# First weights in four parts around the halves of x, x normalised by halves, a later wait for the identity

**Profiler page.** One profiled execution on the slowest core, in us unless ns is written; L12 is line 12 of the kernel. 1 busy time (PEld: TensorE's weight loads), 2 busy tenths in 40 slices (PEclk: granted clock), 3 DMA queues, 4 the chain that ended last, 5 costly groups with the idle time before them and its releaser, 6 DMA issues.

```text
span 1091.5 us, 21391 instructions
## 1 busy us (share of the span) xinstructions
PE 1006.2 (92%) x7492; PEld 840.4 (77%) x7492; DVE 712.1 (65%) x1438; ACT 453.7 (42%) x1365; POOL 395.2 (36%) x446
## 2 busy tenths in 40 slices
PE   3999999999999999977878999987999999987997
PEld 3888888888888888866767888875777777765885
DVE  5577676767676767647996334342357777787984
ACT  2544343434343434344413443433334544443552
POOL 3165454545454545427734342530000000101331
PEclk9999999999999999997888999996579999998997
DMA  9210000000000000002020000000000000000000
GB/s 376 90 81 2 1 1 0 0 0 0 0 0 0 0 0 0 0 1 70 13 53 1 1 0 0 0 0 1 1 1 2 1 0 0 0 1 1 20 19 39
DMA packets 5384, 21.14 MB, mean 19 GB/s; under 512 B 1848, under 2 KB 2112, under 8 KB 4384
## 3 DMA queue, kind: packets, MB, share of 16 engines
q1 hardware_dynamic: 4224, 18.51, 4.5%
q0 software_dynamic: 544, 1.44, 0.5%
q10 hardware_dynamic: 576, 0.66, 0.2%
HBM read 18.51 MB, written 2.10 MB: 19 GB/s over the span
## 4 chain that ended last, share of the span: by engine, by line
PE 60%; issue 16%; DVE 12%; POOL 5%; ACT 4%; DMA 1%; ACTq 0%; POOLq 0%; DVEq 0%
PE ps L452 7%; PE ps L748 6%; PE ps L454 5%; PE ps L453 5%; PE ps L587 5%; POOL hT_lo L1767 4%; PE ps L522 4%; PE ps L539 3%; PE ps L761 3%; PE ps L568 2%; PE ps L776 2%; DVE arena L1258 2%; PE ps L553 2%; PE ps L826 1%; PE ps L742 1%
## 5 line engine op out<-in xcount | busy, mean ns | idle before, releaser
L1686 POOL TENSOR_TENSOR arena<-arena 96x256 f32<-96x256 f32 x256 | 208.9, 835 | 214.7 <-DVE arena L1258 214.6
L943 ACT ACTIVATE arena<-ps,arena 128x128 f32<-128x128 f32 x256 | 90.4, 365 | 198.6 <-DVE arena L1268 190.8
L1257 DVE TENSOR_TENSOR arena<-ps,rope_c 96x512 f32<-96x512 f32 x128 | 87.8, 686 | 128.3 <-PE ps L454 128.2
L452 PE MATMUL ps<-xn_lo,wc_hi 128*96 (+1 forms) x512 | 154.1, 301 | 1.0 <-ACTq L316 0.9
L919 ACT ACTIVATE arena<-ps 128x256 f32<-128x256 f32 (+2 forms) x260 | 110.0, 479 | 106.1 <-PE ps L553 44.7
L454 PE MATMUL ps<-xn_hi,wc_hi 128*96 (+1 forms) x512 | 143.4, 280 | 0.0
L453 PE MATMUL ps<-xn_hi,wc_lo 128*96 (+1 forms) x512 | 143.0, 279 | 0.0
L1767 POOL TENSOR_TENSOR hT_lo<-arena,hT_hi 128x512 fp32r<-128x512 f32 x64 | 83.7, 1330 | 111.4 <-ACT hT_hi L1054 111.3
L1112 ACT ACTIVATE late<-ps,arena 128x128 f32<-128x128 f32 x256 | 73.0, 368 | 103.9 <-DVE arena L1484 103.9
L452 PEld LDWEIGHTS ps<-xn_lo,wc_hi 128*96 128x96 f32 x512 | 82.3, 161 | 29.0 <-issue 18.5
L1384 DVE SCALAR_TENSOR_TENSOR x<-ps,arena,x 128x256 f32 (+1 forms) x128 | 53.1, 477 | 73.1 <-PE ps L454 73.0
(11 more groups left out here) (206 smaller groups left out, 2244.1 us busy)
## 6 DMA issues: line engine op xcount, KB each, us to landing
arena<-in_L_ffn_fc_w SPq DMA_DIRECT2D x2, 2048.0 KB, 9.9
x<-in_x SPq DMA_DIRECT2D x2, 1024.0 KB, 7.5
arena<-in_L_xattn_Wq SPq DMA_DIRECT2D x2, 1024.0 KB, 12.5
arena<-in_L_xattn_Wo SPq DMA_DIRECT2D x1, 2048.0 KB, 22.9
out_x<-x SPq DMA_DIRECT2D x4, 512.0 KB, 2.6
arena<-in_L_xattn_w_kc_q SPq DMA_DIRECT2D x2, 768.0 KB, 14.0
arena<-in_L_xattn_W_qr SPq DMA_DIRECT2D x1, 768.0 KB, 17.0
arena<-in_L_ffn_w_down SPq DMA_DIRECT2D x1, 704.0 KB, 4.0
```

The lines of the kernel that those rows point to most:

```text
L452: mm(o, w_hi, m_lo, start=start, stop=False)
L943: last = nc.scalar.activation(prob[:, p % 4, k, :], bank(SB + k // 2)[:, (k % 2) * P:(k % 2 + 1) * P], ACT.Exp, bias=nmax[:, p % 2, k:k + ...
L1257: V.tensor_tensor(t1[:, h, :], q, rc, ALU.mult)
L1686: last = G.tensor_tensor(roped[:, p % 2, h, lo:lo + GT], t1[:, h, lo:lo + GT], t2[:, h, other:other + GT], ALU.add)
```

**Old kernel.**

| what | value |
|---|---|
| time, median of 3 runs | 1093.22 us |
| the three runs | 1086.74, 1093.22, 1093.3 us |
| span of the profiled execution | 1091.5 us |
| mean granted TensorE clock, as a share of full speed | 0.943 |
| TensorE busy | 1006.2 us (92%) |
| VectorE busy | 712.1 us (65%) |
| ScalarE busy | 453.7 us (42%) |
| GpSimd busy | 395.2 us (36%) |

**Computes.**

```
def _layernorm(x, axis=-1, eps=1e-05):
    m = jnp.mean(x, axis=axis, keepdims=True)
    v = jnp.var(x, axis=axis, keepdims=True)
    return (x - m) / jnp.sqrt(v + eps)
...
q_hk = (hidden_q @ Wq.T).reshape(Bv, Sv, H, K)          # H = 16 heads, K = 128
q_big = jnp.einsum('bshk,hkq->bshq', q_hk, w_kc_q)      # 192 columns a head
...
x = x + _L0_xattn_ref(_layernorm(x, axis=-1), ctx_512, ...)
x = x + _L0_ffn_ref(_layernorm(x, axis=-1), ...)
x = x + _L1_xattn_ref(_layernorm(x, axis=-1), ctx_512, ...)
x = x + _L1_ffn_ref(_layernorm(x, axis=-1), ...)
```

**Modification.** The SyncE queue loads the two weights in four parts of four heads each, the first before the first half of x, the second between the halves, the others behind; each part has a semaphore. Statistics, power and normalising go by halves of x, each with its own waits; the first statistics stand on VectorE behind the low parts of four heads, the second behind the first normalising. PREP puts four heads between the two halves of x and four after them. TensorE waits for the identity, context and tables at the first transpose of x instead of at its start.

```diff
--- before.py
+++ after.py
@@ -232,7 +232,8 @@
             return ps[:, i, :].bitcast(BF16)
 
 
-        ld_x, ld_w, ld_wb, ld_c = sem("ld_x"), sem("ld_w"), sem("ld_wb"), sem("ld_c")
+        ld_x, ld_c = sem("ld_x"), sem("ld_c")
+        ld_w = [sem(f"ld_wq{q}") for q in range(4)]
         ld_f1 = sem("ld_f1")
         phase_end = sem("phase_end")
         stored = sem("stored")
@@ -364,13 +365,13 @@
 
         @block.sync
         def _(sp):
-            for half in range(2):
-                b = slice(half * NB // 2, (half + 1) * NB // 2)
-                sp.dma_start(x[:, b, :], a["x"][:, b, :]).then_inc(ld_xb if half else ld_x, 16)
-            for half, ld in enumerate((ld_w, ld_wb)):
-                h = slice(half * H0 // 2, (half + 1) * H0 // 2)
+            for part, ld in enumerate(ld_w):
+                h = slice(part * H0 // 4, (part + 1) * H0 // 4)
                 sp.dma_start(r_wq[:, h, :], a["L0_xattn_Wq"][:, h, :]).then_inc(ld, 16)
                 sp.dma_start(r_wkcq[:, h, :], a["L0_xattn_w_kc_q"][:, h, :]).then_inc(ld, 16)
+                if part < 2:
+                    b = slice(part * NB // 2, (part + 1) * NB // 2)
+                    sp.dma_start(x[:, b, :], a["x"][:, b, :]).then_inc(ld_xb if part else ld_x, 16)
             for name, dst in WEIGHTS2:
                 sp.dma_start(dst, a[name]).then_inc(ld_w2, 16)
             for name, dst in CONSTS:
@@ -399,8 +400,9 @@
 
 
 
-        PREP = ([("wc", h) for h in range(H0 // 2)] + [("x", g) for g in range(NB // 2)]
-                + [("wc", h) for h in range(H0 // 2, H0)] + [("qk", n) for n in range(H0 // 4)]
+        PREP = ([("wc", h) for h in range(H0 // 2)] + [("x", g) for g in range(NB // 4)]
+                + [("wc", h) for h in range(H0 // 2, 3 * H0 // 4)] + [("x", g) for g in range(NB // 4, NB // 2)]
+                + [("wc", h) for h in range(3 * H0 // 4, H0)] + [("qk", n) for n in range(H0 // 4)]
                 + [("vo", n) for n in range(NPAIR // 2)] + [("kv", n) for n in range(NB // 4)])
 
         def is_split(n):
@@ -453,13 +455,13 @@
                 mm(o, w_lo, m_hi, start=False, stop=False)
                 return mm(o, w_hi, m_hi, start=False, stop=stop)
 
-            pe.wait_ge(ld_ctx, 16 * len(FIRST))
             for n, (kind, m) in enumerate(PREP):
                 if n >= 8:
                     split = is_split(n - 8)
                     pe.wait_ge(prep_lo if split else prep_whole, uses(n - 8, split))
                 to = prep_out(n)[0]
                 if kind == "x":
+                    pe.wait_ge(ld_ctx, 16 * len(FIRST))
                     pe.wait_ge(xn_ready, GB * (m + 1))
                     for k in range(GB):
                         for c in range(DC):
@@ -467,7 +469,7 @@
                                                        xn_all[:, (GB * m + k) % (NB // 2), c * P:(c + 1) * P],
                                                        ident[:])
                 elif kind == "wc":
-                    pe.wait_ge(ld_w if m < H0 // 2 else ld_wb, 32)
+                    pe.wait_ge(ld_w[4 * m // H0], 32)
                     for c in range(DC):
                         last = mm(to[:, c, :], r_wq[:, m, c * P:(c + 1) * P], r_wkcq[:, m, :])
                 elif kind == "qk":
@@ -1214,27 +1216,36 @@
 
             V.memset(mhalf[:], -0.5)
             V.memset(epst[:], LN_EPS)
-            for b in range(NB):
-                if b % (NB // 2) == 0:
-                    dve.wait_ge(ld_xb if b else ld_x, 16)
-                V.bn_stats(st6[:, b, :], x[:, b, :])
-            step(V.memset(veps[:], 0.0))
-            for b in range(NB):
-                last = V.bn_aggr(mv[:, b, :], st6[:, b, :])
-            step(last)
-            V.tensor_scalar(veps[:], mv[:, :, 1], LN_EPS, None, ALU.add).then_inc(ln_stats, 1)
-
-            def normalise_half(first):
-                for b in range(first, first + NB // 2):
-                    V.tensor_scalar(xn_all[:, b % (NB // 2), :], x[:, b, :], mv[:, b, 0:1], rstd[:, b:b + 1],
+            HB = NB // 2
+
+            def statistics(half):
+                blocks = range(half * HB, (half + 1) * HB)
+                own = slice(half * HB, (half + 1) * HB)
+                dve.wait_ge(ld_xb if half else ld_x, 16)
+                for b in blocks:
+                    V.bn_stats(st6[:, b, :], x[:, b, :])
+                step(V.memset(veps[:, own], 0.0))
+                for b in blocks:
+                    last = V.bn_aggr(mv[:, b, :], st6[:, b, :])
+                step(last)
+                V.tensor_scalar(veps[:, own], mv[:, own, 1], LN_EPS, None, ALU.add).then_inc(ln_stats, 1)
+
+            def normalise_half(half):
+                for b in range(half * HB, (half + 1) * HB):
+                    V.tensor_scalar(xn_all[:, b % HB, :], x[:, b, :], mv[:, b, 0:1], rstd[:, b:b + 1],
                                     ALU.subtract, ALU.mult).then_inc(xn_ready, 1)
 
             for n in range(len(PREP)):
+                if n == H0 // 4:
+                    statistics(0)
                 if n == H0 // 2:
                     dve.wait_ge(ln_rstd, 1)
                     normalise_half(0)
+                    statistics(1)
+                if PREP[n] == ("x", NB // 4):
+                    dve.wait_ge(ln_rstd, 2)
                     dve.wait_ge(prep_mm, H0 // 2 + NB // 4)
-                    normalise_half(NB // 2)
+                    normalise_half(1)
                 if is_split(n):
                     dve.wait_ge(prep_hi, uses(n, True))
                     src, hi, lo = prep_out(n)
@@ -1656,8 +1667,10 @@
         @block.gpsimd
         def _(pool):
             G = nc.gpsimd
-            pool.wait_ge(ln_stats, 1)
-            G.tensor_tensor(rstd[:], veps[:], mhalf[:], ALU.pow).then_inc(ln_rstd, 1)
+            for half in range(2):
+                own = slice(half * NB // 2, (half + 1) * NB // 2)
+                pool.wait_ge(ln_stats, half + 1)
+                G.tensor_tensor(rstd[:, own], veps[:, own], mhalf[:, own], ALU.pow).then_inc(ln_rstd, 1)
 
             pool.wait_ge(ld_ctx, 16 * len(FIRST))
             hc = DCTX // 2
```

**After the run.**

| | before | after |
|---|---|---|
| median of 20 runs | 1092.01 us | 1095.96 us |
| lowest to highest | 1086.5 to 1095.0 us | 1093.62 to 1098.55 us |
| span of the profiled execution | 1091.5 us | 1093.6 us (its own time: 1095.45 us) |
| end of the preparation: TensorE's first matmul of the first phase | 48.27 us | 52.46 us |
| rest of the profiled span | 1043.23 us | 1041.14 us |

The account below looks back on a forecast made before the run. The prediction took TensorE's wait for the identity to bound the preparation, then VectorE's chain: 1.0 us lost, 2.7 won by four fewer products, 37.16 to about 35.5. Forecast 1091.2 us, range 1085.5 to 1094.0.

Parts of the forecast that it names:

- A gain of 1.7 us in the preparation: End of the preparation: 37.16 us becomes about 35.5, or a gain of 3 us if the power is shorter.
- Four products fewer: TensorE, behind the second half of x: four products stand instead of eight, 2.7 us less of the 5.35.
- still has slack before the key transposes: GpSimd's rope of the context in the preparation: starts later but does not delay the key transposes; no size given.
- 2.7 us: VectorE's normalising of the first half of x: begins at 18.8 us, takes 2.7 us, then the second statistics follow.
- VectorE became the chain: Preparation: TensorE starts 8.4 us earlier but does not end the stage that early, because VectorE becomes the chain.
- put at 29.4 us: VectorE, second half of x: normalising begins at 29.4 us instead of 28.36, so 4.4 us gained become 1.0 lost.
- the weights landed at 7.46 us and not 6.3: Head of the load queue: the first quarter of weights lets TensorE start near 6.3 us instead of 14.75.
- the power for half the columns: Before the first normalising: costs as much as for all columns, 2.92 us, so normalising begins at 18.8 instead of 23.2.
- TensorE's idle gap: TensorE in the preparation, while VectorE is the chain: idle for some 5 us before the second half of x.
- The low clock: TensorE after the gap: 1.24 us a head instead of 0.65; with longer second statistics, stage 2 us later, 1095 us.
- TensorE's wait until 14.75 us: Start of the preparation: TensorE's chain waits on the identity's load; removing that wait starts TensorE 8.4 us earlier.

**Why the prediction was wrong.**

**The outcome and its main cause.** A gain of 1.7 us in the preparation and a time of 1091.2 us were forecast; measured were 1095.96 us, a loss of 0.43% (0.28% to 0.57%), with the preparation ending at 52.46 us instead of 48.27. (1.7 us off the median then known, 1093.22, would be 1091.5; the forecast does not say where the other 0.3 us come from.) The main cause is a collision that the change created. GpSimd turns the context with four instructions, and the last two of them now run beside the second normalising on VectorE (blocks 8 to 15 of x), whose eight instructions then take 6.79 us instead of 2.68. Holding GpSimd's work back behind the normalising took all of the loss away (preparation ends at 47.60 us, ratio to the kernel before 0.9998, interval 0.9975 to 1.0021). Moving GpSimd's work beside the normalising in the kernel before, with nothing else changed, made that kernel slower by 0.64% (0.42% to 0.86%).

**The sum, with the chain's own starts.** The second normalising starts at 29.43 us instead of 28.36: 1.07 lost. The transposes of its last six blocks start at 35.08 instead of 29.90, so 5.18 us late, of which 4.11 is the collision. From there to the end of the last weight product it took 6.28 us instead of 7.27. Four products fewer give back 2.68 (half of 5.35), but twelve transposes took 2.79 instead of 1.92 (three times 0.64) and four products 3.48 instead of 2.68, at a granted clock of 0.50 to 0.77 instead of 1.00: 1.7 lost. 1.07 + 4.11 + 1.7 - 2.68 = 4.2 us, the measured 4.19. Without the collision the other three terms come to 0.1 us.

**The step that failed.** The prediction looked at GpSimd's context work only for when it ends ("still has slack before the key transposes"). That was true: ScalarE's copies, which need it, came at 41.78 us, and even with the work put off to 31.68 us its end at 39.05 did not reach the end of the stage. What it left out, and so put at nothing, is what that work does to the engine beside it while it runs: 4.11 us on the chain. The change makes GpSimd wait for the second statistics. That moves the work from 16.9 to 24.3 us, where VectorE mostly took low parts out of PSUM (the remainders left when the rounded copy is subtracted), to 27.0 to 34.5 us. There its first two instructions again stand beside low parts, the last two beside the normalising.

**The row that told of it.** The profile before showed the same eight normalising instructions taking 3.49 us in the first half and 2.68 in the second, the longest 1232 ns beside a median of 407. The long one started at 23.19 us and ended near 24.4, when GpSimd's last context instruction had ended (21.93 + 2.34 = 24.27). The prediction used 2.7 us and passed over the 0.8 us between the two.

**Why the normalising stood still.** In the kernel after, the two longest normalising instructions took 2435 and 2504 ns, and each ended about 0.15 us after the GpSimd instruction beside it (2.50 and 2.34 us); none exceeded 412 ns once GpSimd was kept away. The trace agrees here with the Trainium skill: its page "SBUF — State Buffer", section "Who interferes with whom", says that a VectorE tensor_scalar, if its operands meet certain conditions, can take the pair of ports that GpSimd needs, and that the one that starts second stands still until the first is done. VectorE's low parts were not held up: four of them for the weights, which read PSUM and SBUF, took 1.94 us beside two of GpSimd's context instructions and 1.94 with GpSimd idle. That agrees with the same section of the Trainium skill, which says that a VectorE instruction with at most one SBUF input, outside the modes that use both port pairs, is not held up.

**What was right.** VectorE became the chain, as forecast. The second normalising was put at 29.4 us and came at 29.43, though by errors that cancel: the weights landed at 7.46 us and not 6.3, and the power for half the columns took 1.65 us and not 2.92. It is luck in another way too: with the same instructions up to there, it began at 28.86 us in the kernel with GpSimd's work held back. TensorE's idle gap was put at some 5 us and was 4.9 (27.4 to 32.3), but only through the collision: without it the gap was 3.2 us.

**The low clock.** The prediction named it as a way to lose, not as a term. With the collision gone it still cost 1.5 us: sixteen transposes took 2.98 us instead of 2.56 (four times 0.64) and four products 3.74 instead of 2.68, at a granted clock of 0.85 and 0.69. That is more than the 1.0 us by which this order's gain, 0.67 us, fell short of the 1.7; its second normalising began 0.5 us earlier than forecast. Filling half of TensorE's idle time with spare products left the time from the first of these transposes to the end of the stage as it was (17.82 us against 17.87), so what lowers the clock was not found.

**The loads and the identity.** TensorE's wait until 14.75 us was real but not what bound the stage. With only the new loads and the late wait for the identity, TensorE started at 7.50 us, but the first normalising began at 22.85 us, against 23.19 before, because statistics and power came later with x. The context work then fell on that normalising (8.15 us instead of 3.49), the preparation ended at 54.13 us, and the kernel was slower by 0.51% (0.30% to 0.73%).

**What to carry to other kernels.**

When a change moves a wait, list what the waiting engine does afterwards and which instructions of the other engines will then run beside it: slack at its end says nothing about that. In this kernel GpSimd's elementwise work cost nothing beside VectorE's low parts, which read PSUM (1.94 us for four of them either way), and up to 5.5 us beside VectorE's scaling from SBUF to SBUF (8.15 us instead of 2.68). One wait that kept the two apart was worth 4.3 us between the medians (1091.62 us against 1095.96). A group whose longest instruction is three times its median is a warning to be followed up before its mean is used in a sum.

**What the runs showed of the hardware that was not expected.**

Between two GpSimd instructions in a row, VectorE got about one normalising instruction through and then stood still for the whole of the next. Where GpSimd's context work began before the second normalising of the kernel before, the four instructions that the chain shows there took 6.87 us, and the other four, with GpSimd done, 1.37 us:

```profile
27.32 6.87 DVE arena L1229 x4
34.19 0.14 issue
34.32 2.79 PE ps L466 x12
```

GpSimd, in contrast, lost nearly nothing: its four instructions took 7.38 us from start to end there and 7.34 in the kernel before. In the kernel after with the collision removed, the granted clock fell while TensorE was busy with transposes, after their first three groups of four at 0.63 us each, and a gap half filled beforehand did not prevent it.
